# A Mamba-2 block with a ternary feed-forward on 8 cores: one weight pass on GpSimd, one state copy on ScalarE, and a new step order

## The chip, the cores and the metric

The kernel runs on all 8 cores of one Trainium2 chip. Each core works on 2 of the 16 sequences and gets a copy of all weights; the cores exchange nothing. A core has five engines that run side by side and wait for each other by semaphores: TensorE (PE, matrix products into PSUM), VectorE (DVE), ScalarE (ACT), GpSimd (POOL, which does not touch PSUM in this kernel) and SyncE (SP, which only issues DMAs here). The metric is the device time of the slowest core in microseconds (us).

## What is computed

`x` has 16 sequences of 512 tokens with 256 channels. Per sequence:

```python
u  = layernorm(x)
x1 = x + layernorm(u + mamba2(u))
out = x1 + layernorm(ffn(layernorm(x1)))
# mamba2: z, xBC, dt = split(u @ in_proj.T); xBC = silu(causal conv of 4 taps + bias)
#         dt = softplus(dt + bias); 8 heads of 64, state 128:
#         S_t = exp(-dt A) S_(t-1) + dt x_t B_t;  y_t = S_t C_t + D x_t
#         y = y * silu(z); y * rsqrt(mean(y*y)) * norm_w @ out_proj.T
# ffn:    gelu(h @ T(W1).T + b1) @ T(W2).T + b2, W1 1024x256, W2 256x1024
# T(w):   scale = max(mean(|w|), 1e-8); clip(round(w / scale), -1, 1)
```

T(w) is 1 where w > scale/2, -1 where w < -scale/2, else 0. The kernel does it in two passes over each 128 x 2048 weight: the first gives (w >= -scale/2) - 1, the second adds (w > scale/2).

## The kernel before

A core's 1024 tokens are 8 tiles (t = 0 to 7) of 128 tokens, 4 per sequence. The state recurrence is done in chunks of one tile. The stages, which overlap:

- **Start.** Layernorm of the x tiles in pairs ("ln1", "u"), transposes on PE ("uT"), and a split of every fp32 operand in a high and a low part ("uT hi" on ACT, "uT lo" on DVE, "w hi", "w lo" for weights).
- **Convolution.** "conv in" makes 12 blocks of 128 channels in PSUM (6 per sequence); four taps follow: "tap0" and "tap1" on ACT, the rest on DVE ("taps", L782, two blocks at a time), "add tap1" on GpSimd (L616) and "silu" on ACT (L1120).
- **dt.** A chain of 15 small DVE steps ("softplus"), then ACT's logarithm ("log dt", L1148), copies of it on GpSimd ("log dt rows", L623), PE's "head sums" (L1366) and DVE's "split sums".
- **Weights.** "abs sum" (ACT, L1088) and "abs sums" (PE) give the mean of |w|; "w1" and "w2" on DVE (L864 to L872) compute a threshold with three instructions on one column and then do the two passes. w1 is needed from "x1" and the first "up" on, and w2 from the first "gelu" on, since later buffers take the place of the fp32 weights.
- **Scan, per tile t.** "x token", "B and G" and its copy "B G copy" (L1187), "mask G" (GpSimd, L668), "diff" (PE, L1379, two halves 2t and 2t+1) and its exponential "decay" (ACT, L1170), "mix" (DVE, L904, decay matrix times masked G, 1024 columns), "intra" (PE, L1423), "state" (PE, L1432), "new state", "scale state", "inter", "inter decay" (DVE, L896), "skip" and "add inter" (GpSimd, L661 and L675), "y", "gate", then transposes, "gate lo" and "project" (PE, L1449). The tiles 3 and 7 end a sequence and leave no state. The states of tile 0 and tile 4 start a sequence: they are only copied from PSUM (pS, the same bank as pE) to S.
- **Feed-forward, per pair of tiles.** Layernorm, "up" (L1471), "gelu", splits, "down" (L1510), final layernorm and store.

The order of all steps on all engines comes from one list, ORDER, of (step, number). Each engine runs through it in order and executes the steps that are its own. A step waits for semaphores where it needs data or a free buffer; everything behind it on the same engine then waits too. Where a PSUM bank changes hands, `after_last_user` looks up in ORDER who used it last. ScalarE loads a function table whenever a step needs another one than the last (exp/ln, silu, gelu).

## Time and profile before

| | |
|---|---|
| median of 3 runs | 142.13 us (142.02 to 144.34) |
| the profiled execution | 143.29 us |
| its span on core 3, the slowest | 141.6 us |
| spans of the other cores | 138.5 to 140.2 us |
| busy on core 3: PE, DVE, ACT, POOL | 122.2, 117.4, 108.0, 95.2 us |

The rows further below are of core 3 unless they say otherwise. Busy time counts an engine's instructions; what it lacks to the length of a stage is time in which the engine waited. Numbers in brackets behind a timeline row are the idle time before it and what ended it.

### The profile page before, as it was taken

The page shows a single profiled execution, that of the slowest core. Times are in us where ns is not written, and L with a number is a line of the kernel's source. Part 1 is how long each engine was busy: PE and PEld are TensorE (multiplying, and loading weights), DVE is VectorE, ACT ScalarE, POOL GpSimd, SP SyncE. Part 2 cuts the span into 40 slices and gives each one's busy share as a digit, 9 for nine tenths or more (in the row PEclk, how much of TensorE's full clock was granted, in tenths as well). Part 3 has the DMA queues.
Part 4 walks back from the last instruction along what each step waited for, and adds up shares of the span by engine and source line. Part 5 has one row for each costly group of instructions (what it writes and reads, how often), then busy time and mean ns, then how long its engine had stood idle before and what let it go on. Part 6 is the DMA issues. An engine that isn't in the chain of part 4 may idle for free.

```text
span 141.6 us, 2970 instructions; the slowest of 8 cores (138.5 to 141.6 us)
## 1 busy us (share of the span) xinstructions
PE 122.2 (86%) x937; PEld 100.4 (71%) x937; DVE 117.4 (83%) x258; ACT 108.0 (76%) x209; POOL 95.2 (67%) x125
## 2 busy tenths in 40 slices
...
DMA packets 3571, 6.27 MB, mean 44 GB/s; under 512 B 610, under 2 KB 2788, under 8 KB 3300
## 3 DMA queue, kind: packets, MB, share of 16 engines
...
q8 instruction: 8, 0.13, 0.4%
...
HBM read 5.03 MB, written 1.05 MB: 43 GB/s over the span
## 4 chain that ended last, share of the span: by engine, by line
DVE 32%; PE 27%; issue 12%; ACT 11%; POOL 8%; DMA 4%; DVEq 2%; SPq 1%; POOLq 0%; ACTq 0%
DVE acc L782 6%; DMA X<-x 4%; PE pC L1471 4%; DVE R L904 3%; PE pZ L1449 3%; PE pT L1273 3%; PE pC L1310 3%; PE pE L1379 2%; PE pZ L1345 2%; DVEq L728 2%; DVE w_t L870 2%; DVE uTl L997 2%; DVE wx_f L896 2%; DVE pZ L960 2%; POOL rs L552 2%
## 5 line engine op out<-in xcount | busy, mean ns | idle before, releaser
L782 DVE SCALAR_TENSOR_TENSOR acc<-pC,colp,acc 128x510 f32<-128x510 f32 (+2 forms) x24 | 16.4, 739 | 1.1 <-ACT acc L1104 1.0
L1252 ACT ACTIVATE w_f<-pC,colp 128x256 f32<-128x256 f32 x32 | 13.4, 472 | 4.5 <-PE pC L1471 3.1
L1471 PE MATMUL pC<-wz_hi,w_t 128*128 128x256 f32 x64 | 16.6, 295 | 0.1
L1471 PE MATMUL pC<-wz_lo,w_t 128*128 128x256 f32 x64 | 15.8, 283 | 0.0
L1310 PE MATMUL pC<-uTh,wx_hi 128*128 128x512 f32 (+1 forms) x28 | 11.8, 425 | 2.9 <-DVE uTl L765 2.9
L1057 ACT ACT_TABLE_LOAD x10 | 12.8, 1283 | 1.0 <-PEq L1556 0.8
L616 POOL TENSOR_TENSOR acc<-acc,xbc 128x511 f32<-128x511 f32 x10 | 13.1, 1328 | 0.1
L1471 PEld LDWEIGHTS pC<-wz_hi,w_t 128*128 128x128 f32 x64 | 12.2, 191 | 1.3 <-DVE wz_lo L984 0.9
L1471 PEld LDWEIGHTS pC<-wz_lo,w_t 128*128 128x128 f32 x64 | 12.3, 191 | 0.2 <-issue 0.2
L1170 ACT ACTIVATE R<-pE 128x512 f32<-128x512 f32 x16 | 9.6, 600 | 3.2 <-PE pE L1379 3.1
L904 DVE SCALAR_TENSOR_TENSOR R<-R,bg 128x1024 f32<-128x1024 f32 x8 | 11.4, 1427 | 0.0
L675 POOL TENSOR_TENSOR wx_f<-wx_f 128x512 f32<-128x512 f32 x6 | 8.9, 1486 | 2.7 <-DVE wx_f L896 2.4
L1310 PE MATMUL pC<-uTl,wx_hi 128*128 128x512 f32 (+1 forms) x28 | 10.7, 384 | 0.0
L701 POOL TENSOR_TENSOR uTl<-w_f,uTh 128x512 fp32r<-128x512 f32 x6 | 7.8, 1292 | 3.6 <-ACT uTh L1261 3.6
L1423 PEld LDWEIGHTS pY<-xtok,R 128*64 128x64 f32 x256 | 8.1, 138 | 2.9 <-DVE R L904 2.1
L1510 PE MATMUL pC<-w_t,uTh 128*128 128x256 f32 x40 | 10.0, 287 | 0.0
L1510 PE MATMUL pC<-w_t,uTl 128*128 128x256 f32 x40 | 9.7, 279 | 0.0
L1273 PE MATMUL pT<-ident,u 128*128 128x128 f32 x16 | 4.1, 360 | 6.5 <-DVE u L748 5.5
L1449 PE MATMUL pZ<-wout_hi,wx_hi 128*128 128x256 f32 x32 | 9.7, 302 | 0.0
L1379 PE MATMUL pE<-drhs,dlhs 128*128 128x512 f32 x16 | 7.9, 494 | 2.0 <-ACT R L1170 1.5
L997 DVE TENSOR_TENSOR uTl<-w_f,uTh 128x512 fp32r<-128x512 f32 x10 | 7.2, 718 | 2.9 <-ACT uTh L1261 2.7
L1423 PE MATMUL pY<-xtok,R 128*64 128x64 f32 x256 | 9.2, 225 | 0.4 <-DVE R L904 0.4
...
## 6 DMA issues: line engine op xcount, KB each, us to landing
...
```

The source lines that it names most:

```text
L616: nc.gpsimd.tensor_tensor(acc[q % RING][:, 1:L], acc[q % RING][:, 1:L], xbc[q // CH][:, q % CH, 1:L], ALU.add).then_inc(tap1_added, 1)
L782: nc.vector.scalar_tensor_tensor(acc[q % RING][:, tap:L], conv_bank(q)[:, 0:L - tap], colp[:, w:w + 1], acc[q % RING][:, tap:L], ALU.mult, ...
L904: nc.vector.scalar_tensor_tensor(Rt, Rt, F32_MAX, bg[t % J][:, 1, :].unsqueeze(1).to_broadcast([P, NH, P]), ALU.min, ALU.mult).then_inc(mi ...
L997: nc.vector.tensor_tensor(hl[:, 2 * q:2 * q + 2, :], hf[q % 2][:], hh[:, 2 * q:2 * q + 2, :].bitcast(F32), ALU.subtract).then_inc(hl_ready ...
L1057: nc.scalar.preload_act_table_set(table)
L1252: nc.scalar.activation(hf[q % 2][:, c, :], pF[q % 2][:, c * HALF:(c + 1) * HALF], ACT.Gelu, bias=colp[:, m:m + 1]).then_inc(gelu_ready, 1)
L1310: nc.tensor.matmul(conv_bank(q)[:, half], wx_hi[:, m, c, :], part[:, c, cols], start=first, stop=False)
L1379: nc.tensor.matmul(pE[:], dlhs[:, t % TB, :], rhs.rearrange("p h t -> p (h t)"), start=True, stop=True).then_inc(diff_ps, 1)
L1423: last = nc.tensor.matmul(pY[half, cols], R[:, t % TB, h, half], xtok[t % XTOKS][:, cols], start=True, stop=True)
L1449: last = nc.tensor.matmul(pP[:, j * DM:(j + 1) * DM], part[t % J][:, c, :], w[:, c, :], start=(c, k) == (0, 0), stop=(c, k) == (KI - 1, 2))
L1471: last = nc.tensor.matmul(pF[q % 2][:, c2 * HALF:(c2 + 1) * HALF], w1_t[:, c, m * P:(m + 1) * P], part[n % 2][:, c, :], start=(c, k) == (0 ...
L1510: last = nc.tensor.matmul(f_out(n, j), part[:, c, j * P:(j + 1) * P], w2_t[:, c, :], start=False, stop=(c, j) in last_of_bank and part is hl)
```

## The change

1. The first pass over w1 and w2 moves from DVE to GpSimd, as a step of its own ("below"). The three instructions on the threshold stay on DVE as the step "threshold". The steps "w1" and "w2" keep the second pass alone.
2. The copy of the first state of the second sequence (t = 4) moves from DVE to ACT as the step "first state".
3. ORDER is written anew: the same steps with these three names more, in another sequence on every engine.

```diff
 ORDER = [
     ("ln1 first", 0), ("ln1 first", 1), ("ln1 pow first", 0), ("ln1 pow first", 1), ("u first", 0), ("u first", 1),
-    ("uT", 0), ("ln1", 1), ("uT hi", 0), ("w hi", 0), ("uT lo", 0), ("ln1 pow", 1), ("a log", 0), ("w hi", 1),
+    ("uT", 0), ("ln1", 1), ("w hi", 0), ("uT hi", 0), ("ln1 pow", 1), ("uT lo", 0), ("a log", 0), ("w hi", 1),
...
+            def below(n):
+
+                wf, wt = ((w1_f, w1_t), (w2_f, w2_t))[n]
+                pool.wait_ge(tern[n], 3)
+                nc.gpsimd.tensor_scalar(wt[:], wf[:], nthr[:, n:n + 1], 1.0, ALU.is_ge,
+                                        ALU.subtract).then_inc(tern[n], 1)
...
-            def ternary(n, wf, wt, done):
+            def threshold(n):
...
-                dve.wait_ge(tern[n], 3)
-                nc.vector.tensor_scalar(wt[:], wf[:], nthr[:, one], 1.0, ALU.is_ge, ALU.subtract).then_inc(tern[n], 1)
+
+            def ternary(n, wf, wt, done):
                 dve.wait_ge(tern[n], 4)
-                nc.vector.scalar_tensor_tensor(wt[:], wf[:], thr[:, one], wt[:].bitcast(F32), ALU.is_gt,
+                nc.vector.scalar_tensor_tensor(wt[:], wf[:], thr[:, n:n + 1], wt[:].bitcast(F32), ALU.is_gt,
                                                ALU.add).then_inc(done, 1)
...
             def new_state(t):
                 b, i = divmod(t, TB)
-                if i == TB - 1:
+                if i == TB - 1 or t == TB:
                     return
                 dve.wait_ge(state_ps, states(t) + 1)
                 if i == 0:
-
-                    need(dve, inter_ps, states(t))
                     nc.vector.tensor_copy(S[:], pS[:]).then_inc(s_ready, 1)
...
+            def first_state(_):
+                act.wait_ge(state_ps, states(TB) + 1)
+                act.wait_ge(inter_ps, states(TB))
+                nc.scalar.copy(S[:], pS[:]).then_inc(s_ready, 1)
```

What the new list does, at the places that matter here. In it line numbers are shifted: the first pass is L716, the second L880, taps L790, log dt rows L624, wout lo L610, add tap1 L617, mask G L669, skip L662, diff rhs L641, and on PE "diff" is L1390, "intra" L1434, "B and G" L1414.

VectorE, from the last two taps of convolution blocks 6 and 7 (acc0, acc1) to the first mix (R), before:

```order
L782 SCALAR_TENSOR_TENSOR acc0<-pC2,colp,acc0 128x509
L782 SCALAR_TENSOR_TENSOR acc1<-pC0,colp,acc1 128x509
L864 TENSOR_SCALAR thr<-pT 128x1
L867 TENSOR_SCALAR nthr<-thr 128x1
L868 TENSOR_SCALAR thr<-thr 128x1
L870 TENSOR_SCALAR w1_t<-w1_f,nthr 128x2048
L872 SCALAR_TENSOR_TENSOR w1_t<-w1_f,thr,w1_t 128x2048
L904 SCALAR_TENSOR_TENSOR R<-R,bg0 128x1024
```

And after, around the same weight, between the end of the first and the start of the second "split sums" (c_rhs, c_lhs):

```order
L860 SCALAR_TENSOR_TENSOR c_rhs<-xtok2,colp,pG 32x128
L880 SCALAR_TENSOR_TENSOR w1_t<-w1_f,thr,w1_t 128x2048
L855 CAST xtok2<-pG 128x128
L860 SCALAR_TENSOR_TENSOR c_lhs<-xtok2,colp,pG 32x128
L860 SCALAR_TENSOR_TENSOR c_rhs<-xtok2,colp,pG 32x128
```

The second pass of w1 now stands between the two "split sums" and so ahead of the taps of blocks 6 and 7; the threshold and the first pass are gone from this place (the threshold stands in the softplus chain, behind its step 10).

GpSimd, from the scaling of the output weights to "diff rhs" (drhs), before:

```order
L604 TENSOR_SCALAR wout_f<-wout_f,colp 128x256 x4
L616 TENSOR_TENSOR acc0<-acc0,xbc0 128x511
L616 TENSOR_TENSOR acc1<-acc1,xbc0 128x511
L609 TENSOR_TENSOR wout_lo<-wout_f,wout_hi 128x1024
L616 TENSOR_TENSOR acc2<-acc2,xbc0 128x511
L623 TENSOR_SCALAR lnd4<-sps 128x4x16 x4
L628 TENSOR_TENSOR etot<-ecum 128x64
L616 TENSOR_TENSOR acc3<-acc3,xbc0 128x511
L616 TENSOR_TENSOR acc4<-acc4,xbc0 128x511
L616 TENSOR_TENSOR acc5<-acc5,xbc0 128x511
L640 TENSOR_TENSOR drhs<-c_rhs,colp 64x512 x2
```

And after:

```order
L617 TENSOR_TENSOR acc0<-acc0,xbc0 128x511
L617 TENSOR_TENSOR acc1<-acc1,xbc0 128x511
L605 TENSOR_SCALAR wout_f<-wout_f,colp 128x256 x4
L617 TENSOR_TENSOR acc2<-acc2,xbc0 128x511
L617 TENSOR_TENSOR acc3<-acc3,xbc0 128x511
L716 TENSOR_SCALAR w1_t<-w1_f,nthr 128x2048
L624 TENSOR_SCALAR lnd4<-sps 128x4x16 x4
L610 TENSOR_TENSOR wout_lo<-wout_f,wout_hi 128x1024
L617 TENSOR_TENSOR acc4<-acc4,xbc0 128x511
L641 TENSOR_TENSOR drhs<-c_rhs,colp 64x512
```

The first pass of w1 stands ahead of the log-dt rows (lnd4), and two adds of taps ahead of it; wout_lo has moved behind the log-dt rows. The first pass of w2 stands further down on GpSimd, between "mask G" of tile 2 (bg0) and "skip" of tile 2 (wx_f<-xtok2):

```order
L653 TENSOR_TENSOR wout_f<-xtok2,dtdec 128x512
L676 TENSOR_TENSOR wx_f<-wx_f 128x512
L669 AFFINE_SELECT bg0<-bg0 128x128
L716 TENSOR_SCALAR w2_t<-w2_f,nthr 128x2048
L662 TENSOR_TENSOR wx_f<-xtok2,colp 128x512
L641 TENSOR_TENSOR drhs<-c_rhs,colp 64x512 x2
L669 AFFINE_SELECT bg1<-bg1 128x128
```

PE, from the last matrix product of "project" 0 (pZ) to the first of "project" 1, before:

```order
L1449 MATMUL pZ<-wout_hi,wx_lo 128x256
L1423 MATMUL pY<-xtok2,R 64x64 x16
L1273 MATMUL pG<-ident,xbc1 128x128
L1403 MATMUL pG<-xbc1 128x128
L1273 MATMUL pT<-ident,xbc1 128x128 x4
L1379 MATMUL pE<-drhs,dlhs 128x512
L1411 MATMUL pG<-S,xbc0 128x512
L1449 MATMUL pZ<-wout_hi,wx_hi 128x256
```

And after:

```order
L1460 MATMUL pZ<-wout_hi,wx_lo 128x256
L1390 MATMUL pE<-drhs,dlhs 128x512
L1434 MATMUL pY<-xtok2,R 64x64 x16
L1284 MATMUL pG<-ident,xbc1 128x128
L1414 MATMUL pG<-xbc1 128x128
L1284 MATMUL pT<-ident,xbc1 128x128 x4
L1460 MATMUL pZ<-wout_hi,wx_hi 128x256
```

The first half of tile 4's decay matrix (pE<-drhs,dlhs) has moved ahead of "intra" 2 and of "B and G" 4 (pG), and "inter" 3 (pG<-S) behind "project" 1. On ACT the copy S<-pE stands between "gate hi" 2 and "B G copy" 6; on DVE it is gone from between "gate lo" 2 and "x1" 0.

## Rows read from the trace of the kernel before

**Rows 1.** Spans and granted clocks of two cores

```profile
core 3: 141.6 us, clock 0.992
core 6: 140.2 us, clock 0.997
```

**Rows 2.** Stages of core 3: length, then busy us of PE, PEld, DVE, ACT, POOL

```profile
16.53:44.63 28.10, 25.76 (x128) 19.75 (x127) 22.89 (x59) 27.74 (x46) 23.16 (x28) 1.00 0.15 51
44.63:70.73 26.10, 23.83 (x190) 16.90 (x188) 25.87 (x32) 25.10 (x45) 16.36 (x17) 1.00 0.00 1
70.92:91.13 20.21, 19.32 (x193) 14.60 (x195) 19.76 (x39) 12.82 (x27) 18.00 (x20) 1.00 0.01 2
91.13:137.29 46.16, 46.07 (x408) 43.25 (x404) 37.91 (x100) 36.01 (x82) 26.40 (x33) 1.00 0.04 13
```

**Rows 3.** Timeline of VectorE, the two weight preparations: start, us

```profile
44.65 1.45 DVE L870 TENSOR_SCALAR w_t<-w_f,nthr 128x2048 fp32r<-128x2048 f32 x1
46.14 2.35 DVE L872 SCALAR_TENSOR_TENSOR w_t<-w_f,thr,w_t 128x2048 fp32r<-128x2048 f32 x1
53.79 1.29 DVE L870 TENSOR_SCALAR w_t<-w_f,nthr 128x2048 fp32r<-128x2048 f32 x1
55.12 2.35 DVE L872 SCALAR_TENSOR_TENSOR w_t<-w_f,thr,w_t 128x2048 fp32r<-128x2048 f32 x1
```

**Rows 4.** Timeline of VectorE at the copy of the state

```profile
80.20 0.68 DVE L945 COPY S<-pE 128x512 f32<-128x512 f32 x1
```

**Rows 5.** Groups of GpSimd by form: busy us, mean ns of one

```profile
L604 POOL TENSOR_SCALAR wout_f<-wout_f,colp 128x256 f32<-128x256 f32 x4 | 1.9, 491 | 0.0
L623 POOL TENSOR_SCALAR lnd<-sps 128x64 f32<-128x64 f32 x4 | 0.9, 243 | 2.6 <-ACT sps L1148 2.6
L569 POOL CAST drhs<-drhs 128x896 fp32r<-128x896 f32 x1 | 0.9, 936 | 0.0
L596 POOL TENSOR_TENSOR wz_lo<-wz_f,wz_hi 128x1024 fp32r<-128x1024 f32 x1 | 2.4, 2402 | 0.0
```

**Rows 6.** Timeline of GpSimd and, last row, PE, 28 to 36 us

```profile
28.41 2.38 POOL L609 TENSOR_TENSOR wout_lo<-wout_f,wout_hi 128x1024 fp32r<-128x1024 f32 x1 [1.75 <-ACT wout_hi L1078]
34.66 0.86 POOL L623 TENSOR_SCALAR lnd<-sps 128x64 f32<-128x64 f32 x4 [2.62 <-ACT sps L1148]
35.66 0.46 PE L1366 MATMUL pG<-tri,dA 128*128 128x128 f32 x2 [0.49 <-POOL lnd L623]
```

**Rows 7.** Timeline of ScalarE: the logarithm of dt

```profile
34.31 0.26 ACT L1148 ACTIVATE sps<-sps 128x64 f32<-128x64 f32 x1
```

**Rows 8.** The chain that ended last, where it changes over to PE

```profile
70.18 0.61 DVE wx_f L896
70.92 0.30 PE pG L1273
72.15 0.44 PE pE L1379
```

**Rows 9.** VectorE and GpSimd at the same time, and the same alone

```profile
10.04 2.24 DVE L759 TENSOR_SCALAR u<-X,mv,rs 128x256 f32<-128x256 f32 x2 [0.22 <-POOL rs L579]
16.64 0.73 DVE L759 TENSOR_SCALAR u<-X,mv,rs 128x256 f32<-128x256 f32 x2
10.17 1.95 POOL L596 TENSOR_TENSOR wx_lo<-wx_f,wx_hi 128x768 fp32r<-128x768 f32 x1 [0.16 <-ACT wx_hi L1074]
67.01 2.56 DVE L904 SCALAR_TENSOR_TENSOR R<-R,bg 128x1024 f32<-128x1024 f32 x1
66.18 1.05 POOL L661 TENSOR_TENSOR wx_f<-xtok,colp 128x512 f32<-128x512 f32 x1
67.18 0.30 POOL L668 TENSOR_SCALAR_AFFINE_SELECT bg<-bg 128x128 f32<-128x128 f32 x1
67.44 1.05 POOL L661 TENSOR_TENSOR wx_f<-xtok,colp 128x512 f32<-128x512 f32 x1
77.87 1.22 DVE L904 SCALAR_TENSOR_TENSOR R<-R,bg 128x1024 f32<-128x1024 f32 x1
```

More of the change, by code:

```diff
@@ L51 @@
-    ("softplus", 14), ("z", 2), ("dt floor", 0), ("step decay", 0), ("taps", 2), ("log dt", 0), ("tap0", 6),
-    ("sums", 0), ("log dt rows", 0), ("sum exps", 0), ("chunk decay", 0), ("head sums", 0), ("add tap1", 3),
-    ("conv in", 10), ("split sums", 0), ("z silu", 2), ("add tap1", 4), ("tap1", 6), ("z", 3), ("silu", 2),
-    ("add tap1", 5), ("dt decay", 0), ("tap1", 7), ("silu", 3), ("head sums", 1), ("diff rhs", 0), ("z silu", 3),
-    ("split sums", 1), ("xT", 0), ("diff lhs", 0), ("z", 4), ("diff rhs", 1), ("x token", 0), ("tap0", 7),
@@ new lines @@
+    ("silu", 1), ("add tap1", 4), ("silu", 2), ("w1", 0), ("silu", 3), ("head sums", 1), ("diff rhs", 0),
+    ("diff lhs", 0), ("xT", 0), ("z silu", 3), ("tap0", 6), ("z", 4), ("silu", 4), ("split sums", 1), ("tap0", 7),
+    ("conv in", 11), ("tap1", 7), ("add tap1", 5), ("x token", 0), ("taps", 3), ("z silu", 4), ("diff rhs", 1),
+    ("silu", 5), ("B and G", 0), ("x state", 0), ("diff", 0), ("z", 5), ("add tap1", 6), ("decay", 0),
+    ("B G copy", 0), ("tap0", 8), ("diff", 1), ("mask G", 0), ("B and G", 1), ("skip", 0), ("decay", 1), ("xT", 1),
@@ new lines @@
+    ("diff lhs", 1), ("mix", 0), ("diff", 2), ("add tap1", 7), ("conv in", 12), ("tap1", 8), ("decay", 2),
+    ("x token", 1), ("state", 0), ("tap1", 9), ("diff rhs", 2), ("intra", 0), ("tap0", 9), ("new state", 0),
+    ("abs sum", 1), ("taps", 4), ("chunk decay", 0), ("diff", 3), ("x state", 1), ("conv in", 13), ("diff rhs", 3),
+    ("decay", 3), ("abs sums", 1), ("B G copy", 1), ("add tap1", 8), ("y", 0), ("diff", 4), ("diff lhs", 2),
+    ("inter", 1), ("threshold", 1), ("decay", 4), ("add tap1", 9), ("tap0", 10), ("xT", 2), ("inter decay", 1),
```

116 lines of the change are left out of this document (56 added, 60 removed), and 20 rows, old and new, of the table ORDER.

## The prediction

> **What bounds the kernel now.** I read the spans of the cores, then the busy time of each engine by stage, then the chain that ended last and the timelines of VectorE (DVE), ScalarE (ACT), GpSimd (POOL) and TensorE (PE) around the places that the change touches. The slowest core, core 3, spans 141.6 us of a profiled execution of 143.29 us, so 1.7 us lie around the span; the next core spans 140.2 us [rows 1]. The median of the runs is 142.13 us, 1.16 us under the profiled one. I make the sum on core 3 and carry the difference over to the median.
>
> The stages [rows 2] show that no engine is the bound from end to end:
> - From 16.53 us (the first convolution tap) to 70.73 us, 54.20 us, ACT is busy 27.74 + 25.10 = 52.84 us. It idles 1.36 us in all. DVE is just as full in the second half (25.87 of 26.10), less so in the first (22.89 of 28.10).
> - From 70.92 to 91.13 us PE has 19.32 of 20.21 us and DVE 19.76; ACT only 12.82, POOL 18.00.
> - From 91.13 to 137.29 us PE is busy 46.07 of 46.16 us, at full clock. Behind it lie 4.3 us of last statistics and stores, which the change leaves as they are.
>
> The chain that ended last runs over DVE up to 70.8 us and hands over to PE at 70.92 us, at the "B and G" step of token tile 4, which waited for DVE to clear pG [rows 8]. That chain alone says "DVE is the bound, relieve it". The stage table says that beside DVE stands an ACT with 1.36 us to spare, and that behind 91 us only PE counts. This is what decides the worth of the change.
>
> **The change, part by part.**
> *First pass on GpSimd.* DVE loses two instructions: 1.45 us for w1 and 1.29 us for w2 [rows 3]; start to start it is 1.49 and 1.33, 2.82 us. *State copy on ScalarE.* DVE loses the copy of t = 4 at 80.20 us: 0.68 us long [rows 4]. DVE's work falls by 3.5 us in all. The three small threshold instructions stay on DVE, but those of w1 move ahead, into the softplus chain, and w2's second pass (2.35 us) moves from 55 us to behind the "gate lo" of tile 1, at 67 us or later. Up to "inter decay" of tile 2, DVE so has 1.49 us less for w1 and 1.33 + 2.35 us less for w2: some 5.2 us.
>
> *What ACT does with it.* In both orders ACT has the same steps ahead of "B G copy" of tile 4: the same taps, silus, eight decays, both absolute sums, and the same number of table loads. So it can't come to that step more than its 1.36 us of idle time earlier, however much DVE is relieved. Half a microsecond of it stands in front of table loads and short steps and will stay; the rest waits for PE and thereby for DVE. I take 0.9 us.
>
> *What PE does with it.* "B and G" of tile 4 starts at 70.92 us, behind DVE's release of its bank. In the new order the first half of tile 4's decay matrix ("diff" 8, 0.44 us in [rows 8]) stands ahead of that step and fills a wait of PE; I count 0.3 us. In 70.92 to 91.13 us PE idles 0.89 us [rows 2]; there DVE loses 0.68 us of copy and gets w2's 2.35 us, of which it has the room that it gained earlier. I count half of the idle time, 0.45 us. From 91 us on every microsecond gained ahead is carried through, since PE has next to nothing to wait for there: 0.09 us idle [rows 2].
>
> *The GpSimd side.* No row of before has a compare of 2048 columns on POOL. The nearest rows [rows 5] are its one-input instructions: four of 256 columns take 1.90 us (0.475 each), four of 64 columns 0.86 us (0.215 each). That is 0.26 us for 192 columns, so 0.215 + 1984 x 1.35 ns = 2.9 us, my value. The cast of 896 columns (0.94 us) would give 2.1 us; the two-input subtraction of 1024 columns (2.40 us) gives 4.8 us. The 2.9 is nearest, being the same opcode; 2.1 to 4.8 are the bounds. The Trainium skill, GPSIMD Engine Reference, section Engine selection, says that one-input work on GpSimd runs at roughly line rate and names VectorE for elementwise work; by line rate the pass would cost under 2.2 us, an estimate from that page, and the sum would be the same, since the pass of w1 ends beside another wait.
>
> *Where it lands.* For w1: POOL idles 1.75 us ahead of wout_lo at 28.41 and 2.62 us ahead of the log-dt rows at 34.66, which wait for ACT's logarithm at 34.31 us [rows 6, 7]. In the new order wout_lo goes behind, the pass stands there instead, and the log-dt rows are queued behind it; for these wait PE's "head sums" at 35.66 us [rows 6]. The threshold comes after eleven softplus steps, near 30.5 us, so the pass ends near 33.4 us, before the logarithm is there: nothing on the path. At 4.8 us it would end at 35.3 us and delay the head sums by about 0.7 us. For w2 the pass stands between "mask G" 2 and "skip" 2, near 60 us. POOL is busy only 16.36 of 26.10 us there [rows 2], so it has the time. Queued behind it are skip 2, diff rhs 4 and 5 and mask G 3, for which "add inter" 2 and "mix" 3 wait; neither starts before DVE is through the chain of 70 us [rows 8], so the queue has some 5 us.
> *ScalarE side.* The copy costs it some 0.68 us, what it takes on DVE [rows 4], with no reason for a great difference, in the stage where it idles 7.4 of 20.2 us. "Diff" 11 of PE is queued behind this copy. Cover gone, it would be 0.7 us.
> *Start.* ACT now takes the first weight split ahead of the first uT copy, which costs that copy up to 0.4 us where the weights land first; the next tile of u waits for its own load and statistics rather than for it. I count nothing.
>
> Sum: 0.9 + 0.3 + 0.45 = 1.65 us off: 141.6 us for an execution like the profiled one, **140.5 us** against the median of 142.13.
>
> **The rivals.**
> 1. *The idle time stays* (no gain). Reordering moves waits rather than removing them; each ACT wait of 0.4 us needs only one PE step placed a little late. For it: PE lacks 2.3 us each to the length of the first two stages [rows 2], in waits that a new order can place anywhere. Against: DVE now arrives early. Time: 142.1 us.
> 2. *The port is held* (slower). VectorE and GpSimd get in each other's way: two tiles of u take 2.24 us instead of 0.73 when wx_lo's 1.95 us subtraction runs on POOL, and a mix takes 2.56 us instead of 1.22 while POOL has skip, mask, skip in a row [rows 9]. A 2.9 us pass on POOL is a longer obstacle than any of these. If mix 2 comes into the pass of w2, it stands up to 2.9 us, and if POOL's next instructions (skip, two diff rhs, 3.1 us) also come first, as mask and skip did at 67 us, up to 6. In the new order mix 2 follows the last taps, and by my count starts within 1 us of the pass's end. From 3.3 us of hold on the 1.6 us of gain and the 1.7 us that DVE is ahead there are used up; at 4.5 us the kernel is 1.2 us slower: 143.3 us. The Trainium skill, GPSIMD Engine Reference, section Key points, says the two share an SBUF interface, with contention for DVE instructions with two SBUF inputs or in a 2-port mode: mix has two, the taps only one (the other is PSUM), w1's and w2's second pass two. By it only mixes and second passes can be held, which agrees with the two rows of 2.24 and 2.56 us; were the taps held too, the sum would be 3 us worse.
> 3. *More than the ceiling* (faster). The 1.36 us holds only if ACT enters at 16.53 us. With u's last tile pulled ahead of the first taps, the transposes and dt come a little earlier, and DVE's 5 us may also clear PE's waits in 70 to 91 us entirely: 1.36 + 0.89 + 0.3 = 2.6 us and some from the start, 3 us: 139.1 us.
>
> **How the numbers follow.** Forecast 0.55 (140.5 us, 139.6 to 141.5), rival 1 0.17 (142.1), rival 2 0.15 (143.3, over 144.9 only with a hold of 6 us), rival 3 0.13 (139.1). The range 139.0 to 143.0 leaves out about 0.15. A measurement of this kernel tells 2%, or 2.8 us, from no change: faster than 139.3 is most of rival 3 and the edge of the forecast, 0.14; slower than 145.0 is the worst of rival 2 and disorder of the new schedule that I haven't seen, 0.05; within, 0.81.
>
> **What will show it.** Right: ACT still busy over 97% from the first tap to B G copy 4, that step 0.9 us earlier after the first tap, PE full from about 90 us on, DVE with some 3 us of idle time between 44 and 71 us where it had 0.23, the two passes on POOL at 2.9 us each. Rival 2 shows as a mix or second pass of over 2 us beside L716. Wrong would be: head sums later than 35.7 us, PE idle behind 91 us in the feed-forward part (its order there changes too, and down 2 and 3 now follow up 2 and 3 closely), or a core whose start is late by a collision like core 3's in u (1.5 us, [rows 9]), which could hide the gain.

## The result, and the profile after

| | before | after |
|---|---|---|
| median | 142.3 us (4 runs) | 154.89 us (4 runs, 153.28 to 156.24) |
| ratio, 95% interval | | 1.0838 (1.0774 to 1.0901) |
| the profiled execution | 143.29 us | 156.24 us |
| span of core 3 | 141.6 us | 151.1 us |
| slowest core behind the median core, mean of the runs | 1.4 us (24 runs beside e5 to e8) | 4.0 us (4 runs) |

The change makes the kernel slower: 8.4% by the ratio, 12.6 us by the medians. The ratio compares the fast executions of both kernels and the medians take in all of them, so the two figures (11.9 and 12.6 us) are not the same. I had forecast 140.5 us, in a range of 139.0 to 143.0. I read core 3 of both traces. It was the slowest before; after the change core 4 is. Spans and granted clocks of core 3 and of the slowest core, after:

```profile
core 3: 151.1 us, clock 0.961
core 4: 154.5 us, clock 0.960
```

GpSimd around the first pass of w1, after (start, us):

```profile
29.69 7.17 POOL L716 TENSOR_SCALAR w_t<-w_f,nthr 128x2048 fp32r<-128x2048 f32 x1 [0.56 <-DVE thr L876]
36.85 0.86 POOL L624 TENSOR_SCALAR lnd<-sps 128x64 f32<-128x64 f32 x4
37.66 2.35 POOL L610 TENSOR_TENSOR wout_lo<-wout_f,wout_hi 128x1024 fp32r<-128x1024 f32 x1
...
41.22 3.08 POOL L641 TENSOR_TENSOR drhs<-c_rhs,colp 64x512 fp32r<-64x512 f32 x1
```

This answers to [rows 5, 6]. The pass takes 7.17 us, not 2.9, and not even the 4.8 of my upper bound; all 16 instances on the 8 cores lie between 7.15 and 7.17. The log-dt rows, which stood at 34.66 us, are at 36.85, although their input is there 2.65 us earlier than before. ScalarE's log dt, to hold against [rows 7]:

```profile
31.66 0.26 ACT L1154 ACTIVATE sps<-sps 128x64 f32<-128x64 f32 x1
```

PE waits for them. Its head sums, which stood at 35.66 us [rows 6], and the stretch around them by engine (length, then busy us of PE, PEld, DVE, ACT, POOL, then the granted clock):

```profile
37.85 0.55 PE L1377 MATMUL pG<-tri,dA 128*128 128x128 f32 x1 [4.72 <-POOL lnd L624]
```

```profile
34.00:42.00 8.00, 4.15 (x12) 3.50 (x13) 2.75 (x6) 3.33 (x7) 8.00 (x8) 0.69 0.01 3
42.00:46.00 4.00, 4.00 (x19) 3.28 (x18) 2.73 (x6) 1.91 (x4) 4.00 (x3) 0.78 0.01 2
```

```profile
34.00:42.00 8.00, 7.51 (x41) 6.16 (x40) 6.62 (x17) 7.96 (x16) 7.29 (x11) 1.00 0.02 4
```

The last row is the same stretch in the kernel before. PE is busy 4.15 us of 8.00 where it had 7.51, DVE 2.75 where it had 6.62: behind one GpSimd instruction most of the core waits. And the granted clock falls around the wait of 4.72 us. The mean of 0.69 is made of two levels, 0.50 (1.2 GHz) from 37.0 to 43.8 us and 1.00 (2.4 GHz) outside it:

```profile
37.00:43.70 6.70, 5.85 (x16) 4.82 (x17) 4.16 (x6) 0.69 (x2) 6.70 (x7) 0.50 0.02 4
```

In it PE's next matrix products of 512 columns take 0.63 us where they took 0.39, so it pays a second time. Decay 0 starts at 49.93 us, 5.3 us later than the 44.63 of [rows 2].

The first pass of w2, after, with what is queued behind it on GpSimd:

```profile
65.31 7.16 POOL L716 TENSOR_SCALAR w_t<-w_f,nthr 128x2048 fp32r<-128x2048 f32 x1
72.44 1.05 POOL L662 TENSOR_TENSOR wx_f<-xtok,colp 128x512 f32<-128x512 f32 x1
73.45 2.48 POOL L641 TENSOR_TENSOR drhs<-c_rhs,colp 64x512 fp32r<-64x512 f32 x2
75.89 2.34 POOL L669 TENSOR_SCALAR_AFFINE_SELECT bg<-bg 128x128 f32<-128x128 f32 x1
78.21 1.27 POOL L676 TENSOR_TENSOR wx_f<-wx_f 128x512 f32<-128x512 f32 x1
```

And VectorE in the same stretch:

```profile
67.99 2.96 DVE L912 SCALAR_TENSOR_TENSOR R<-R,bg 128x1024 f32<-128x1024 f32 x1
...
75.35 2.73 DVE L880 SCALAR_TENSOR_TENSOR w_t<-w_f,thr,w_t 128x2048 fp32r<-128x2048 f32 x1
...
79.58 0.70 DVE L921 TENSOR_TENSOR pY<-pY,wx_f 128x512 f32<-128x512 f32 x1 [1.33 <-POOL wx_f L676]
80.19 2.31 DVE L912 SCALAR_TENSOR_TENSOR R<-R,bg 128x1024 f32<-128x1024 f32 x1
```

Skip 2, the first diff rhs and mask G 3 come 6 to 9 us later than before (skip 2 and mask G 3 stood at 66.18 and 67.18 us, [rows 9]; the diff rhs at 65.18), the second diff rhs 1.6 us. Of that 5.3 us are the delay which w1's pass had already made; the rest, 1 us for skip 2 and 3.4 for mask G 3, is w2's pass. y 2 waits for add inter 2 (the 1.33 us), and mix 3 (R) is at 80.19 us where it stood at 71.90, 3 us more than the delay from w1. The mix inside the pass takes 2.96 us, only 0.4 more than the 2.56 in [rows 9], and ends before the pass does. PE waits 2.59 us in turn, and the clock falls again (0.50 from 84.8 to 88.1 us, 0.89 in the mean of the second row):

```profile
83.25 0.28 PE L1434 MATMUL pY<-xtok,R 128*64 128x64 f32 x2 [2.59 <-DVE wz_f L929]
```

```profile
76.00:91.00 15.00, 12.13 (x115) 8.84 (x112) 12.18 (x19) 8.30 (x17) 13.68 (x13) 0.89 0.01 2
```

On core 0 mix 3 takes 1.29 us in place of 2.31, PE waits 1.57 us at this place, the clock stays at 1.00, and B G copy 4 to decay 15 takes 21.4 us, against 24.6 on core 3. Four cores go one way and four the other, and so the spans spread.

Core 4, the slowest, was late before all that. Its first two tiles of u ran beside GpSimd's wx_lo, two pieces in a row, and took 3.73 us for the 0.73 of most cores; its log dt starts at 35.5 us, where the median core's starts at 31.5:

```profile
9.45 3.73 DVE L767 TENSOR_SCALAR u<-X,mv,rs 128x256 f32<-128x256 f32 x2
9.39 3.63 POOL L597 TENSOR_TENSOR wx_lo<-wx_f,wx_hi 128x768 fp32r<-128x768 f32 x2
```

For every kernel I cut the trace of each core at five ScalarE starts. The cuts lie nearly alike on all cores (within 0.05 us before), so one number stands for a stage. Median over the cores, in us, range in brackets where it is over 0.2:

| kernel | start of log dt | log dt to decay 0 | to B G copy 4 | to decay 15 | to last centering |
|---|---|---|---|---|---|
| before | 32.27 (31.3-34.3) | 10.31 | 26.87 | 21.06 | 45.72 (45.3-45.8) |
| after | 31.48 (31.0-35.5) | 17.72 (16.8-18.3) | 27.18 | 23.02 (21.4-24.8) | 46.06 |
| e1 passes on DVE | 33.00 (31.1-34.4) | 13.44 (13.0-14.3) | 26.90 | 20.78 | 46.09 |
| e2 w1 on DVE | 31.90 (30.8-35.7) | 13.32 (13.0-14.4) | 28.71 (28.5-29.6) | 23.11 (21.4-25.1) | 46.06 |
| e3 w2 on DVE | 32.64 (31.3-34.3) | 17.67 (16.8-18.4) | 25.38 | 20.78 | 46.12 |
| e5 w1 late | 31.56 (30.8-34.6) | 11.26 (11.3-12.0) | 27.14 | 20.78 | 46.09 |
| e9 no first pass | 32.16 (31.2-33.4) | 10.32 | 26.16 | 21.06 | 45.74 |
| e14 mult-add, old start | 31.19 (30.9-32.9) | 11.27 (11.3-12.0) | 26.22 (25.1-26.2) | 19.77 (19.8-20.6) | 46.08 |

The loss of 10.0 us from log dt on is 7.4 us in the first stretch, 0.3 in the second, 2.0 in the third and 0.3 in the last. The 2.6 us between that and the 12.6 us of the medians is the slowest core, now 4.0 us behind the median core and not 1.4.

### The profile page after: what moved, and what is told of

It reads as the page before. It is cut to its first block, busy times and chain, and to the rows that moved or that the text cites. A ratio compares the mean times of both kernels' runs of the same rounds, so it can differ in the third digit from the quotient of the medians.

```text
span 154.5 us, 2970 instructions; the slowest of 8 cores (146.0 to 154.5 us)
## 1 busy us (share of the span) xinstructions
PE 125.8 (81%) x937; PEld 103.4 (67%) x937; DVE 121.2 (78%) x255; ACT 108.1 (70%) x210; POOL 112.9 (73%) x127
## 3 DMA queue, kind: packets, MB, share of 16 engines
HBM read 5.03 MB, written 1.05 MB: 39 GB/s over the span
## 4 chain that ended last, share of the span: by engine, by line
PE 29%; ACT 13%; issue 12%; DVE 10%; POOL 6%; DVEq 1%; POOLq 0%; ACTq 0%
PE pC L1482 7%; PE pC L1521 5%; PE pZ L1460 4%; PE pT L1284 2%; PE pY L1434 2%; ACT acc L1110 2%; PE pG L1422 2%; POOL bg L669 1%; PE pE L1390 1%; ACT L1063 1%; ACT R L1176 1%; ACT xbc L1126 1%; PE pZ L1356 1%; DVE uTl L1003 1%; ACT sz L1131 1%
## 5 line engine op out<-in xcount | busy, mean ns | idle before, releaser
L716 POOL TENSOR_SCALAR w_t<-w_f,nthr 128x2048 fp32r<-128x2048 f32 x2 | 14.3, 7161 | 3.2 <-DVE thr L876 3.2
L790 DVE SCALAR_TENSOR_TENSOR acc<-pC,colp,acc 128x510 f32<-128x510 f32 (+2 forms) x24 | 16.4, 737 | 0.1
L912 DVE SCALAR_TENSOR_TENSOR R<-R,bg 128x1024 f32<-128x1024 f32 x8 | 13.0, 1629 | 2.7 <-ACT R L1176 2.7
L1321 PE MATMUL pC<-uTh,wx_hi 128*128 128x512 f32 (+1 forms) x28 | 12.5, 449 | 2.7 <-DVE uTl L773 2.3
L617 POOL TENSOR_TENSOR acc<-acc,xbc 128x511 f32<-128x511 f32 x10 | 13.8, 1392 | 0.9 <-DVE acc L790 0.9
L1434 PEld LDWEIGHTS pY<-xtok,R 128*64 128x64 f32 x256 | 8.4, 141 | 6.8 <-DVE R L912 3.6
L1434 PE MATMUL pY<-xtok,R 128*64 128x64 f32 x256 | 9.5, 229 | 3.5 <-DVE wz_f L929 3.5
L1321 PE MATMUL pC<-uTl,wx_hi 128*128 128x512 f32 (+1 forms) x28 | 11.5, 412 | 0.0
L1003 DVE TENSOR_TENSOR uTl<-w_f,uTh 128x512 fp32r<-128x512 f32 x10 | 7.7, 768 | 4.2 <-ACT uTh L1272 4.0
L641 POOL TENSOR_TENSOR drhs<-c_rhs,colp 64x512 fp32r<-64x512 f32 x8 | 10.7, 1346 | 0.0
L702 POOL TENSOR_TENSOR uTl<-w_f,uTh 128x512 fp32r<-128x512 f32 x6 | 8.6, 1431 | 2.4 <-ACT uTh L1272 2.4
L1110 ACT ACTIVATE acc<-pC,colp 128x512 f32<-128x512 f32 x11 | 8.6, 778 | 2.4 <-PE pC L1339 2.4
L1321 PEld LDWEIGHTS pC<-uTh,wx_hi 128*128 128x128 f32 x28 | 7.0, 249 | 4.5 <-DVE uTl L773 2.7
```

What stands on the lines that cost most here:

```text
L617: nc.gpsimd.tensor_tensor(acc[q % RING][:, 1:L], acc[q % RING][:, 1:L], xbc[q // CH][:, q % CH, 1:L], ALU.add).then_inc(tap1_added, 1)
L716: nc.gpsimd.tensor_scalar(wt[:], wf[:], nthr[:, n:n + 1], 1.0, ALU.is_ge, ALU.subtract).then_inc(tern[n], 1)
L790: nc.vector.scalar_tensor_tensor(acc[q % RING][:, tap:L], conv_bank(q)[:, 0:L - tap], colp[:, w:w + 1], acc[q % RING][:, tap:L], ALU.mult, ...
L912: nc.vector.scalar_tensor_tensor(Rt, Rt, F32_MAX, bg[t % J][:, 1, :].unsqueeze(1).to_broadcast([P, NH, P]), ALU.min, ALU.mult).then_inc(mi ...
L1110: nc.scalar.activation(acc[q % RING][:], conv_bank(q)[:], ACT.Identity, bias=colp[:, CB.start + m:CB.start + m + 1], scale=colp[:, w:w + 1 ...
L1321: nc.tensor.matmul(conv_bank(q)[:, half], wx_hi[:, m, c, :], part[:, c, cols], start=first, stop=False)
```

## The experiments

All ratios are against the kernel before, timed beside each run on the same chip. First, which part costs.

**e1.** Both first passes back on VectorE, and the two steps "below" out of ORDER:

```diff
             def ternary(n, wf, wt, done):
+                if n in (0, 1):
+                    dve.wait_ge(tern[n], 3)
+                    nc.vector.tensor_scalar(wt[:], wf[:], nthr[:, n:n + 1], 1.0, ALU.is_ge,
+                                            ALU.subtract).then_inc(tern[n], 1)
                 dve.wait_ge(tern[n], 4)
```

> The changed kernel with both first passes back on VectorE, each directly ahead of its second pass; the new order and the state copy on ScalarE stay. If the 7.16 us passes on GpSimd cost it all (theory Q: the queue behind them), the time is 139.5 to 142 us, ratio 0.98 to 1.00, head sums start some 3 us earlier than in the kernel before, near 33 us, and PE has no gap of over 1 us there. If the new order is bad by itself (theory O), it stays over 148 us.

Measured: 146.54 us, ratio 1.0195 (1.011 to 1.0279). Neither theory holds in full: 6.4 points of the ratio, some 9 us, are the passes on GpSimd, and the rest of the change costs near 3 us by itself. The head sums are early (33.28 us on core 4), as expected, but PE then waits further on. VectorE and PE of core 4 in this run:

```profile
35.96 1.87 DVE L881 TENSOR_SCALAR w_t<-w_f,nthr 128x2048 fp32r<-128x2048 f32 x1
37.86 4.26 DVE L884 SCALAR_TENSOR_TENSOR w_t<-w_f,thr,w_t 128x2048 fp32r<-128x2048 f32 x1
...
43.59 0.35 DVE L860 SCALAR_TENSOR_TENSOR c_rhs<-xtok,colp,pG 32x128 fp32r<-32x128 f32 x1
```

```profile
44.09 0.30 PE L1288 MATMUL pG<-ident,xbc 128*128 128x128 f32 x1 [2.95 <-DVE c_rhs L860]
```

The two passes of w1 stand between the two "split sums" (c_rhs), and PE's "B and G" 0 waits 2.95 us for the second. Worse, at this place GpSimd is full (adds of taps, diff rhs), and the passes take 1.87 and 4.26 us in place of 1.45 and 2.35 [rows 3].

**e2, e3.** The same edit for one weight alone, with `if n in (0,)` and `if n in (1,)`:

> Only the first pass of w1 is back on VectorE; that of w2 stays on GpSimd. Theory Q: the stop of 4.7 us of PE ahead of the head sums and the clock drop behind it go, 7 us off: 146 to 149 us, and what is left over the time before is the price of the pass of w2, about 5 us. Theory P (VectorE and GpSimd hold each other through the port, above all at mix 2 in the pass of w2): at most 2 us off, 153 us.

Measured: 151.54 us, ratio 1.0536 (1.044 to 1.0632), between the two theories' times.

> Only the first pass of w2 is back on VectorE; that of w1 stays on GpSimd. Theory Q: 5 us off, 149 to 151 us, with the head sums still at 37 to 38 us and PE at the lower clock behind them. Theory P: 153 or more is off the table, 145 to 148 us, since mix 2 (2.96 us), mix 3 (2.31) and the waits behind them go.

Measured: 149.65 us, ratio 1.0368 (1.0231 to 1.0505), as theory Q has it. From after's 1.0838, taking back w1 alone gives 3.0 points (4.3 us), less than the 7 expected, and w2 alone 4.7 points (6.7 us); both 6.4 points. The parts don't add because the passes of w1, back on VectorE, meet e1's new wait. By the port theory w2 should have carried nearly all of it; in the stage table w1's pass costs 4.4 us of the stretch from log dt to decay 0 (17.72 against 13.32), and VectorE is not held in it: on core 3 its four taps inside the pass take 2.71 us, as before, and then it stands idle from 34.0 to 39.1 us. So the port is not what w1's pass costs; what is queued behind the pass is.

**e5.** Of e1 one step moved:

```diff
-    ("silu", 1), ("add tap1", 4), ("silu", 2), ("w1", 0), ("silu", 3), ("head sums", 1), ("diff rhs", 0),
+    ("silu", 1), ("add tap1", 4), ("silu", 2), ("silu", 3), ("head sums", 1), ("diff rhs", 0),
...
-    ("conv in", 11), ("tap1", 7), ("add tap1", 5), ("x token", 0), ("taps", 3), ("z silu", 4), ("diff rhs", 1),
+    ("conv in", 11), ("tap1", 7), ("add tap1", 5), ("x token", 0), ("taps", 3), ("w1", 0), ("z silu", 4), ("diff rhs", 1),
```

> Both first passes on VectorE in the new order, as in the run before, and both passes of w1 moved in the order from between the two split sums to behind the taps of blocks 6 and 7, where the kernel before has them. In the run before, the stretch from log dt to decay 0 lasts 13.0 to 14.3 us, against 10.3 in the kernel before, and PE waits 2.95 us for the second split sums. Theory W (w1's place is what the new order costs): the stretch is back at 10 to 11 us and the time at 142 to 143.5 us, ratio 0.99 to 1.005. Theory R (the order is bad in many places, or GpSimd's wout_lo behind the log dt rows is the cause): no more than 1 us off, over 145 us.

Measured: 144.49 us, ratio 1.008 (1.0037 to 1.0122). Nearer to theory W, though 1 us above its range: the stretch goes from 13.44 to 11.26 us, and 1.15 points (1.6 us) come back, not much more than the intervals of the two ratios. 0.95 us of it stay: the new order has silu 0 and 1 behind log dt, and PE's "B and G" 0 now waits for a silu (0.78 us).

Then, the price of the pass. **e4** and **e11** cut each pass in four instructions of other forms.

> The changed kernel with each pass on GpSimd cut in four instructions of other forms; the weights that come out are no ternary weights. w1: 512 columns each of compare and subtract, of multiply and add, of compare and subtract with a constant in place of the column nthr, and of compare alone. w2: 256 columns of compare and subtract, 512 of max and subtract, 256 of multiply and add, 1024 of multiply and add. If the compare is what is dear (theory C), compare forms take about 3.5 ns a column (1.8 us for 512) and multiply and add 1.35 to 1.9 (0.8 to 0.9 us for 512, 1.3 to 1.9 for 1024). If the length is (theory L: the price per column rises with the columns of one instruction), 512 columns of any form cost alike and 1024 more than twice as much. If the two operations are (theory T), only the compare alone is cheap.

Core 3, in the order of the text. The second row holds the first and second instruction together, so that multiply and add on 512 columns has 0.68 us. The 256 columns of multiply and add fell beside a mix and took 1.13; the last row is the same on core 7 with nothing beside it:

```profile
29.55 2.01 POOL L729 TENSOR_SCALAR w_t<-w_f,nthr 128x512 fp32r<-128x512 f32 x1 [0.55 <-DVE thr L888]
...
29.55 2.69 POOL L729 TENSOR_SCALAR w_t<-w_f,nthr 128x512 fp32r<-128x512 f32 x2 [0.55 <-DVE thr L888]
...
32.20 1.92 POOL L729 TENSOR_SCALAR w_t<-w_f 128x512 fp32r<-128x512 f32 x1
34.10 1.57 POOL L727 TENSOR_SCALAR w_t<-w_f,nthr 128x512 fp32r<-128x512 f32 x1
...
62.91 1.14 POOL L729 TENSOR_SCALAR w_t<-w_f,nthr 128x256 fp32r<-128x256 f32 x1
...
64.04 1.99 POOL L729 TENSOR_SCALAR w_t<-w_f,nthr 128x512 fp32r<-128x512 f32 x1
...
67.13 1.12 POOL L729 TENSOR_SCALAR w_t<-w_f,nthr 128x1024 fp32r<-128x1024 f32 x1
...
70.22 0.47 POOL L729 TENSOR_SCALAR w_t<-w_f,nthr 128x256 fp32r<-128x256 f32 x1
```

> The changed kernel with each pass on GpSimd cut in four instructions of 512 columns: w1 in multiply and subtract, add and add, max alone, multiply and max; w2 in compare and add, multiply alone, max and min, subtract and multiply. The weights that come out are no ternary weights. In the first such run 512 columns took 2.01 us as compare and subtract, 2.00 as max and subtract, 1.57 as compare alone and 0.69 as multiply and add. If it is multiply and add that are cheap and every other operation that is dear: 0.7 us for add and add and multiply alone, 1.5 to 2.1 for the others. If only the pair multiply and add is cheap: 1.5 to 2.1 us for all but multiply alone. If only compare, max and min are dear: 0.7 us for multiply and subtract, add and add, subtract and multiply, multiply alone.

On core 0, 512 columns: multiply and subtract 2.02 us, add and add 2.02, max alone 1.57, multiply and max 2.00, compare and add 2.01, **multiply alone 1.57**; max and min 2.21 and subtract and multiply 2.42 beside other work. Two of its rows, multiply and subtract, and multiply alone:

```profile
28.55 2.02 POOL L726 TENSOR_SCALAR w_t<-w_f,nthr 128x512 fp32r<-128x512 f32 x1 [0.57 <-DVE thr L885]
...
66.33 1.57 POOL L724 TENSOR_SCALAR w_t<-w_f,nthr 128x512 fp32r<-128x512 f32 x1
```

Of the forms tried only the pair multiply and add is cheap: 0.47, 0.68 and 1.12 us for 256, 512 and 1024 columns, 0.84 ns a column. Any other pair costs 1.9 to 2.0 us for 512, 3.4 ns a column (1.14 at 256, 7.17 at 2048), a single operation 1.57. The compare is no more to blame than add and add. Theory L falls too: 256 to 512 to 2048 columns is a straight line.

**e6** puts `ALU.mult, ALU.add` in place of `ALU.is_ge, ALU.subtract` in both passes; **e14** is e6 with the first 35 steps of the order in the old sequence. Neither computes ternary weights: they price the change as it would be with a cheap pass.

> The changed kernel with multiply and add in place of compare and subtract in both passes on GpSimd, nothing else; the weights that come out are no ternary weights. From 0.475, 0.69 and 1.125 us for 256, 512 and 1024 columns a pass should take 2.0 us, which is below the 2.9 us that the forecast counted on. If the forecast missed only by the price of the pass, the time is 140 to 141 us (ratio 0.98). If w1's place in the new order costs on its own, the stretch from log dt to decay 0 is 11 to 12.5 us, not 10.3, and the time 143 to 145 us (ratio 1.00 to 1.015).

Measured: 143.8 us median (140.56 to 144.97), with the slowest core on average 3.2 us behind the median core. The stretch from log dt to decay 0 was 12.0 us and B G copy 4 came 25.1 us later. The median core had become 1.3 us faster than before's (138.3 against 139.6); the late core ate it.

> The kernel with multiply and add in both passes on GpSimd (no ternary weights) with the first 35 steps of its order in the old sequence. If the new start makes the late core, the slowest core is 1.0 to 1.5 us behind the median core instead of 3.2, and the time 1.5 us lower, 141 to 142 us, ratio 0.99 to 0.995. If it doesn't, the distance stays over 2 us.

Measured: 141.45 us, ratio 0.9919 (0.9883 to 0.9954), the slowest core 1.6 us behind the median core. The pass takes 1.99 us and the log-dt rows wait for ScalarE again:

```profile
29.32 1.99 POOL L721 TENSOR_SCALAR w_t<-w_f,nthr 128x2048 fp32r<-128x2048 f32 x1 [0.56 <-DVE thr L881]
31.66 0.86 POOL L629 TENSOR_SCALAR lnd<-sps 128x64 f32<-128x64 f32 x4 [0.34 <-ACT sps L1159]
```

So with a pass of 2.0 us, under the 2.9 that I counted on, and without the new start, the time is in the forecast's range: 1.1 us off by the ratio, 1.6 us off the median core's span (138.0 against 139.6). The sum comes out near my 1.65 us, but not by my terms. The stage table has 0.65 us in the stretch to B G copy 4, 1.3 us in the next, 0.4 us lost in the last; and the first stretch is 1.0 us longer, which the earlier log dt (31.19 against 32.27 us) pays back.

**The start alone (e8) and the copy alone (e7).**

```diff
-    ("uT", 0), ("ln1", 1), ("uT hi", 0), ("w hi", 0), ("uT lo", 0), ("ln1 pow", 1), ("a log", 0), ("w hi", 1),
+    ("uT", 0), ("ln1", 1), ("w hi", 0), ("uT hi", 0), ("ln1 pow", 1), ("uT lo", 0), ("a log", 0), ("w hi", 1),
```

> The kernel before with the first 35 steps of its order in the sequence of the new one (the first weight split ahead of the first uT copy, u 1 ahead of the first convolution matmuls, tap0 ahead of tap1); nothing else. In the kernel before one core of eight has u 1 (2.0 us for 0.4) beside GpSimd's w lo, in the changed start four to six of eight do in the profiles so far. If that costs, the mean start of log dt is 0.5 us or more later and the time 0.5 to 1.5 us higher; if the new start is neutral, the ratio is 0.997 to 1.003.

Measured: ratio 0.9967 (0.9914 to 1.0021), so no verdict. Log dt does not start later (32.11 us in the median, 32.27 before), and three cores of eight have the collision of u, not four to six. The slowest core lies 1.9 us behind the median core on average of 10 runs, against 1.4 in 24 of the 25 runs of before beside it (one of 152.02 us left out); the difference of 0.5 us is within the spread of the runs. **e12** joins it with the copy:

> The kernel before with the two parts of the change that did no harm by themselves: the state copy on ScalarE (ratio 0.998 alone) and the new sequence of the first 35 steps (0.997 alone). If they add up and are real, the ratio is 0.993 to 0.997; if they were noise, 1.000.

Measured: 143.52 us, ratio 1.0068 (1.0031 to 1.0104). From log dt to the end its cores take 103.96 us, as before (103.95), and the median core spans 139.7 as before (139.5), yet the slowest is 2.1 us behind where before's is 1.3, a difference clear of the spread. In all, kernels with the new start have 1.9 (e8), 2.1 (e1, e12), 2.5 (e5) and 3.2 us (e6), those with the old one 1.05 (e7), 1.2 (e9, one run of 153.2 us left out), 1.6 (e14) and 1.2 to 1.6 (before). So the slowest core is some 0.5 to 0.8 us later with the new start.

What makes a core late can mostly be seen in the traces: it is the collision of two tiles of u with GpSimd's wx_lo. They take 0.73 us without it, 2.2 to 2.4 beside one piece of wx_lo and 3.7 to 3.9 beside both. In six of the seven profiles that have a core with 3.7 us or more, that core is the slowest. Such cores are 7 of 80 in the ten profiles with the new start and 2 of 64 in the eight with the old one, too few to say that the new start makes them. Core 4 of e14 and core 7 of e4 are late without it, for a reason that I have not found.

> The kernel before with the copy of the first state of the second sequence on ScalarE, at the same place of its order; nothing else. VectorE loses 0.68 us in a stretch where it is busy 19.76 of 20.21 us, ScalarE gets 0.6. If it pays, B G copy 4 to decay 15 is 20.4 to 20.8 us instead of 21.06 and the time 0.3 to 0.6 us lower, ratio 0.996 to 0.998; if PE's own work sets that stretch, nothing changes, ratio 1.000.

Measured: ratio 0.9982 (0.9959 to 1.0006), the third stretch 21.02 us against 21.06. The copy changes nothing that can be told.

**e9, the ceiling.** Before, with both first passes gone:

```diff
-                nc.vector.tensor_scalar(wt[:], wf[:], nthr[:, one], 1.0, ALU.is_ge, ALU.subtract).then_inc(tern[n], 1)
-                dve.wait_ge(tern[n], 4)
-                nc.vector.scalar_tensor_tensor(wt[:], wf[:], thr[:, one], wt[:].bitcast(F32), ALU.is_gt,
+                nc.vector.scalar_tensor_tensor(wt[:], wf[:], thr[:, one], wf[:], ALU.is_gt,
```

> The kernel before, in its own order, with both first passes left out and the weight itself as the second operand of the second pass, which so keeps its 2.35 us; the weights that come out are no ternary weights. VectorE loses exactly the 2.8 us that the change meant to take from it, GpSimd gets nothing. If ScalarE's 1.36 us of idle time is the ceiling ahead of B G copy 4, as the forecast said, the stretch from log dt to B G copy 4 (37.2 us before) shrinks by 0.5 to 1.4 us and the time is 0.7 to 1.6 us lower, ratio 0.989 to 0.995. If VectorE's chain alone sets that stretch, it is 2.5 to 2.8 us, ratio 0.980 to 0.983.

Measured: 141.39 us, ratio 0.9928 (0.9893 to 0.9963). 26.87 becomes 26.16 and nothing else moves: 0.7 us out of 2.8 us of VectorE work. It leaves VectorE with 1.6 us of idle time in that stretch, where it had 0.25, and ScalarE with 1.1. In the old order that is all there was to win, however cheap the pass on GpSimd.

**e10.** In the old order, w1's first pass on GpSimd at its longest wait:

```diff
-    ("z silu", 4), ("B and G", 0), ("diff", 0), ("add tap1", 6), ("conv in", 12), ("w1", 0), ("decay", 0),
-    ("B G copy", 0), ("diff", 1), ("mask G", 0), ("xT", 1), ...
+    ("z silu", 4), ("B and G", 0), ("diff", 0), ("add tap1", 6), ("conv in", 12), ("threshold", 0), ("decay", 0),
+    ("B G copy", 0), ("diff", 1), ("mask G", 0), ("below", 0), ("xT", 1), ...
```

> The kernel before, in its own order, with only the first pass of w1 on GpSimd, at the longest wait that GpSimd has behind the log dt rows (behind mask G 0, where it waits 3.7 us), and the second pass of w1 behind the taps of blocks 8 and 9. The pass of 7.2 us is 3.5 us longer than the wait; queued behind it are the x state of tile 1, skip 1 and two diff rhs. Theory Q (what is queued behind the pass pays): the stretch from decay 0 to B G copy 4 is 1.5 to 3.5 us longer than its 26.9 and the ratio 1.01 to 1.025. If the total idle time of GpSimd is what counts (9.7 us of 26.1), the time is as before or up to 1 us lower.

Measured: 156.9 us, far beyond either. Theory Q has the sign right and not the size: PE waits 4.55 us for a diff rhs, the stretch to B G copy 4 is 33.9 us instead of 26.9, and four cores of the profile then run at a granted clock of 0.81 to the end. GpSimd's 9.7 us of idle time were no room.

**e13** does the job with the cheap pair alone: GpSimd computes w / scale + 1.5 * 2^23 and then subtracts that again, which rounds; VectorE clips.

```diff
+            def scaled(n):
+                pool.wait_ge(tern[n], 2)
+                nc.gpsimd.tensor_scalar(wf[:], wf[:], nthr[:, n:n + 1], MAGIC, ALU.mult, ALU.add).then_inc(tern[n], 1)
+            def rounded(n):
+                pool.wait_ge(tern[n], 3)
+                nc.gpsimd.tensor_scalar(wf[:], wf[:], 1.0, -MAGIC, ALU.mult, ALU.add).then_inc(tern[n], 1)
...
+                nc.vector.tensor_scalar(wt[:], wf[:], -1.0, 1.0, ALU.max, ALU.min).then_inc(done, 1)
```

> A kernel that computes the ternary weights in another way, in the order of the kernel before: VectorE gives 1/scale; GpSimd multiplies the weights by it and adds 1.5 * 2^23, and in a second instruction subtracts that again, which rounds to whole numbers (step scaled behind add tap1 6 and mask G 1, step rounded behind mask G 0 and add tap1 7); VectorE clips to -1 and 1 in one instruction of one input (1.3 us) in place of 1.45 and 2.35. w1 is clipped behind the taps of blocks 8 and 9, w2 behind those of 10 and 11. GpSimd gets four instructions of 2.0 us instead of two of 7.2, VectorE loses 4.9 us. If the price of compare was what made the idea fail (theory C), no instruction on GpSimd is over 2.1 us and the time is 0.5 to 1.5 us under that of before, ratio 0.989 to 0.997, the ceiling being that of the run without first passes (0.993). If GpSimd's queue has no room for any such work (theory Q in its strict form), x state 1 and 2 come late and the ratio is 1.00 to 1.02.

Measured: 154.5 us, ratio 1.0814 (1.0773 to 1.0855). **e15**, with the copy besides, gave 154.06:

> The kernel that rounds on GpSimd, with the copy of the first state of the second sequence on ScalarE besides. The copy alone gave 0.998; if it adds, 0.2 to 0.4 us under the run without it.

No GpSimd instruction of the new ones is over 2.0 us. PE of core 0 waits here:

```profile
54.88 0.34 PE L1291 MATMUL pG<-ident,xbc 128*128 128x128 f32 x1 [2.25 <-DVE wx_f L914]
```

and the clock behind it, on core 0 and on core 3 (the column ahead of the DMA share):

```profile
50.00:55.00 5.00, 1.87 (x7) 0.94 (x7) 4.97 (x9) 3.12 (x7) 3.04 (x4) 1.00 0.00 0
55.00:60.00 5.00, 5.00 (x48) 4.44 (x48) 2.99 (x4) 3.12 (x5) 2.71 (x3) 0.66 0.02 3
70.00:100.00 30.00, 29.05 (x277) 22.27 (x276) 27.75 (x52) 18.43 (x39) 21.77 (x26) 0.81 0.01 2
```

```profile
55.00:60.00 5.00, 5.00 (x20) 4.13 (x19) 2.27 (x3) 3.08 (x7) 4.47 (x4) 0.71 0.00 0
70.00:100.00 30.00, 28.75 (x301) 22.45 (x300) 29.16 (x60) 20.25 (x43) 23.49 (x27) 1.00 0.01 2
```

The 0.66 is again a mean: 0.50 from 55.1 to 58.4 us and 1.00 from 58.5 to 63.9, before the 0.81 begins at 64.0. The wait is for inter decay 1, ahead of which I had put the clip of w1. **e16** moves that one step behind it:

```diff
-    ("abs sum", 1), ("taps", 4), ("w1", 0), ("skip", 1), ("inter", 1), ("diff rhs", 2), ("diff", 3),
...
-    ("tap0", 10), ("threshold", 1), ("B and G", 1), ...
+    ("threshold", 1), ("w1", 0), ("B and G", 1), ...
```

> The kernel that rounds on GpSimd, with the clip of w1 moved from ahead of inter decay 1 to behind it and behind the threshold of w2; every engine has the same instructions. If PE's wait of 2.25 us for inter decay 1 sets off the fall of the clock, the wait is under 0.8 us, all cores grant over 0.98, and the time is 141 to 142.5 us, ratio 0.99 to 1.00. If the work on GpSimd is the cause, half the cores stay at 0.87 and the time over 150 us.

Measured: 144.58 us, ratio 1.0147 (1.0097 to 1.0197); the clock stays at 0.99 and over on all cores, core 0:

```profile
55.00:60.00 5.00, 5.00 (x25) 3.82 (x24) 3.63 (x5) 4.51 (x11) 5.00 (x4) 1.00 0.00 0
70.00:100.00 30.00, 28.39 (x294) 22.25 (x291) 29.16 (x61) 19.74 (x42) 25.61 (x32) 1.00 0.01 2
```

So the wait set off the fall: over 9 us hung on the place of one VectorE instruction of 1.8 us. In all 13 executions of e13 and e15 at least two cores have a mean clock of 0.87 to 0.89, in none of the 6 of e16. But the price theory's gain is not there either: the stretch to B G copy 4 is 28.5 us, 1.6 over before. The rows show where VectorE's relief went, though no run takes it apart: where it did w1's passes it now waits 2.77 us for mask G 0, which stands behind the scaling on GpSimd, and mix 0 beside the rounding takes 2.85 us for 1.22. No version that computes the reference beat the kernel before.

## Why the prediction was wrong

Of the 8.4 points of ratio (11.9 us), 6.4 (9.1 us) are the two passes on GpSimd (e1) and 1.15 (1.6 us) w1's place in the new order (e5; in the stage table it is 2.2 us). The last 0.8 points (1.1 us) are what e5 still has over before. They are not taken apart; the last stretch is 0.4 us longer (46.1 for 45.7), and the slowest core is later.

- **Price of the pass, the step that failed most.** "0.215 + 1984 x 1.35 ns = 2.9 us", bounds 2.1 to 4.8; measured 7.17. I took the row of the same opcode (the scaling of the output weights), but that row does multiply and add, the one pair that is cheap, and the pass does compare and subtract. e4 and e11 show it, and e14, where the pass takes 1.99 us and the time is 141.45. The slope from 64 to 256 columns was the slope of another pair. The bounds came from a cast and a two-input subtraction, and no row of before that is wider than a column has a pair other than multiply and add.
- **"The pass ends near 33.4 us, before the logarithm is there: nothing on the path."** It ended at 36.85, with log dt at 31.66. The rule that I gave for a pass of 4.8 us, that the head sums slip, was the right mechanism; at 7.17 PE waited 4.7 us for them, and they came 2.2 us later than before, the sign that I had named for a miss. That PE's clock falls around such a wait (0.50 from 37.0 to 43.8 us) was in no term of mine.
- **"For these [skip 2, diff rhs 4 and 5, mask G 3] the queue has some 5 us."** Up to the end of mask G 3 it needed 7.2 plus 5.7 (3.4 to its start); taking w2's pass back gave 6.7 us (e3).
- **The new order.** I never costed w1's second pass ahead of the second split sums; my own order rows show it there. e5 prices it, with both passes on VectorE, at 1.6 us. "I count nothing" for the start may have been wrong too: the slowest core is 0.5 us (e8) and 0.8 us (e12) later, of which only the second is clear. The late core by a collision in u, which I had named as a sign, came: 3.73 us on core 4.
- **ScalarE's ceiling.** 0.9 us taken, 0.7 measured (e9), and PE's part from 70 us on gave nothing by itself there. That 2.8 us of relief for VectorE bring no more than 0.7, within ScalarE's 1.36 us of idle time, bears this term out. e14's total against my 1.65 us is in part luck: 0.65 us for the 0.9, 1.3 for the 0.75 from 70 us on, and 0.4 lost behind 91 us, where I had none.
- **Rival 2 (the port).** Right in sign, wrong in mechanism: the mix in w2's pass took 2.96 us, and it came out before the pass ended. Taps, with one operand in SBUF and one in PSUM, were not held: four of them inside w1's pass took 2.71 us, as in the kernel before. That agrees with the Trainium skill, GPSIMD Engine Reference, section Key points, which names only VectorE instructions with two SBUF inputs or in a 2-port mode. My sentence that only mixes and second passes can be held was too narrow: the 2.24 us in [rows 9] are of u, which has one input, and in e1 the first pass, with one input too, took 1.87 us for 1.45.
- **The Trainium skill, GPSIMD Engine Reference, section Engine selection**, says that one-input work on GpSimd runs at roughly line rate. By the runs that holds for multiply and add (0.84 ns a column) and for no other pair that I measured (3.4 ns). Its advice to give VectorE the elementwise work was the part to follow.
- **The copy on ScalarE** took 0.59 us, as forecast, and is worth nothing that can be told (0.998).
